# A macaron block on one core: the residual, the norm statistics and their roots one or two expert steps later

## The chip, the cores and the metric

The kernel runs on one core of a Trainium2 chip. The metric is the device time of one execution in microseconds (us); lower is better. The engines are TensorE (PE, its weight loads PEld), VectorE (DVE), ScalarE (ACT), GpSimd (POOL) and SyncE (SP), which issues all transfers.

## What is computed

The input x has 32 sequences of 256 tokens with 128 features, 8192 rows in all. `ffn` is a mixture of eight experts, two chosen for each token, plus a shared one; `attn` is causal attention with 16 heads of 8.

```python
def _swiglu(x, w1, w2, w3):
    return jax.nn.silu(x @ w1) * (x @ w3) @ w2
...
scores = softmax(x_flat @ router_w)
_, sel = top_k(scores + expert_bias[None, :], 2)
out_experts = sum over the two chosen e of scores[e] * _swiglu(x_flat, w1[e], w2[e], w3[e])
ffn(x) = _swiglu(x_flat, sw1, sw2, sw3) + out_experts
...
x = x + 0.5 * ffn(_layernorm(x))
x = x + attn(_layernorm(x))
x = x + 0.5 * ffn(_layernorm(x))
```

## The kernel before

**Stages.** x stays in SBUF for the whole kernel. `ffn_phase` runs as phase 0, then `attention_phase`, then `ffn_phase` as phase 1. Each handles the rows in 16 chunks of 512 rows (4 tiles of 128). Every engine has its own instruction stream, written out by hand in the order in which it is to run; the streams meet in semaphores, and each engine keeps its order.

**A chunk of an FFN phase** has 9 steps e: the shared expert is step 0, the routed ones are 1 to 8, all computed for all rows. Products are made of fp16 halves (hi and lo), three matmuls for each. In a step:

- TensorE, `up` (L547): 3 matmuls into bank `a` (w1) and 3 into bank `b` (w3), each 128x512. Then `down` (L563) of three steps back (LAG = 3): 12 matmuls of 128x128 into `y_b`. So the down of step 8 of a chunk stands behind the up of step 2 of the next. It waits for `h_hi` and `h_lo` of its step. The banks `a` and `b` are two each: the up of a step waits until DVE has read those of two steps before.
- ACT: `silu_a` (L635) turns `a` into silu(a), in place in PSUM (for step 0 into `silu_shared`). `split_h` (L643) makes `h_hi`, the fp16 copy of `h`, for the step before.
- DVE, `swiglu`: `prod` = silu(a) times the gates (L435), then `h` = prod times `b` (L445; L428 for step 0).
- POOL, `low_part` (L696): `h_lo` = h - h_hi.

**Beside it**, in the same streams, run the preparations of later chunks. On DVE these are the gates of the next chunk in 22 small steps (`gates`, placed by GATE_PLACES and GATES_BEGIN, two or three ahead of or behind an `h`), `split_x` (L345), the `residual` that adds the finished y to x (L450), `bn_stats` over the rows of chunk c + 3 (`stats`, L76) and the moments out of them (`norm_moments`, L83 and L85). The names the prediction calls the root are POOL's four small operations `root` = `norm_root` and `norm_shift` (L92, L94, L100, L103): they make rstd and shift out of the moments of chunk c + 3. ACT then makes the normed rows `xn` of that chunk in steps 0 and 1 of chunk c + 1 (`scale`, L609), two tiles behind the silu of each step and ahead of `split_h`; TensorE turns them in step 3. `has_norm` says which chunks there are to prepare: c + 3 below 18 in phase 0, which also prepares two for attention, below 16 in phase 1.

The order of one engine in a step is that of the function `chunk` of its block:

```python
for e in range(STEPS):
    low_part(c, e)
    ...
    if e == 6 and has_norm(c + 3):
        root(c + 3)
```

Of the kernel before, what the change touches and what calls it, by code (L numbers as in the profile page):

```python
# [55 lines left out]
def wait_count(eng, sem, value):  # L56

    if not isinstance(value, int) or value > 0:
        eng.wait_ge(sem, value)
# [5 lines left out]
def chunk_rows(x, c):  # L65

    first = (c - CHUNKS if isinstance(c, int) and c >= CHUNKS else c) * TILES
    return lambda t: x[:, first + t, :]


def norm_stats(dve, nc, c, rows, buf, step, scaled, tiles=range(TILES)):

    if tiles[0] == 0:
        wait_count(dve, scaled, c)
    for t in tiles:
        nc.vector.bn_stats(buf["stats"][:, t, :], rows(t)).then_inc(step, 1)  # L76


def norm_moments(dve, nc, c, buf, step):

    dve.wait_ge(step, c * LN_STEPS + TILES)

    nc.vector.memset(buf["spare"][:, :], 0.0)  # L83
    for t in range(TILES):
        nc.vector.bn_aggr(buf["moments"][:, t, :], buf["stats"][:, t, :]).then_inc(step, 1)  # L85


def norm_root(pool, nc, c, buf, step, rooted):


    pool.wait_ge(step, (c + 1) * LN_STEPS)
    nc.gpsimd.tensor_tensor(buf["var_eps"][:, :], buf["moments"][:, :, 1], buf["eps"][:, :], ALU.add).then_inc(rooted, 1)  # L92
    pool.wait_ge(rooted, 2 * c + 1)
    nc.gpsimd.tensor_tensor(buf["rstd"][:, :], buf["var_eps"][:, :], buf["power"][:, :], ALU.pow).then_inc(rooted, 1)  # L94


def norm_shift(pool, nc, n, c, buf, rooted, shifted):

    pool.wait_ge(rooted, 2 * c + 2)
    nc.gpsimd.tensor_tensor(buf["mean_root"][:, :], buf["moments"][:, :, 0], buf["rstd"][:, :],  # L100
                            ALU.mult).then_inc(shifted, 1)
    pool.wait_ge(shifted, 2 * n + 1)
    nc.gpsimd.tensor_scalar(buf["shift"][:, :], buf["mean_root"][:, :], -1.0, None, ALU.mult).then_inc(shifted, 1)  # L103
# [122 lines left out]
def ffn_phase(nc, x, consts, w, norms, phase, x_dram, out, gates_dram, prepare=None):  # L226

    with ExitStack() as ctx:  # L228
# [54 lines left out]
        def has_norm(c):  # L283
            return c < CHUNKS + 2 * more
# [45 lines left out]
        def _(dve):  # L330
            def stats(c, tiles=range(TILES)):
                if c >= CHUNKS:
                    dve.wait_ge(x_added, c - CHUNKS + 1)
                elif x_dram is not None:
                    dve.wait_ge(x_loaded[c % 2], (c // 2 + 1) * DMA)
                norm_stats(dve, nc, norm0 + c, chunk_rows(x, c), buf, ln_step, ln_done, tiles)

            def norm(c):
                stats(c)
                norm_moments(dve, nc, norm0 + c, buf, ln_step)  # L340


            def split_x(c):
                dve.wait_ge(xhi_done, c + 1 - made)
                nc.vector.tensor_tensor(xt_lo[turned(c)][:, :], turn_bank[:, :], xt_hi[turned(c)][:, :],  # L345
                                        ALU.subtract).then_inc(xlo_done, 1)
# [67 lines left out]
            def beside(c, e, place):  # L414
                at = GATE_PLACES_FIRST if c == 0 else GATE_PLACES
                if c + 1 < CHUNKS:
                    gates(c + 1, at[2 * e + place], at[2 * e + place + 1])
                if c + 2 < CHUNKS and (e, place) in GATES_BEGIN:
                    gates(c + 2, *GATES_BEGIN[e, place])

            def swiglu(c, e):
                n, k = c * STEPS + e, (c + e) % 2
                dve.wait_ge(silu_done, n + 1)
                if e == 0:
                    dve.wait_ge(b_done, n + 1)
                    wait_count(dve, hhi_done, n - 2)
                    wait_count(dve, hlo_done, n - 2)
                    nc.vector.tensor_tensor(h[e % 3][:, :], silu_shared[:, :], b_bank[k][:, :],  # L428
                                            ALU.mult).then_inc(h_done, 1)
                    return  # L430
                gated = c * EXPERTS + e - 1

                wait_count(dve, h_done, n - 1)
                dve.wait_ge(gate_loaded[e - 1], (c + 1) * DMA)
                nc.vector.tensor_tensor(prod[k][:, :], a_bank[k][:, :], gate_wide[c % 2][:, e - 1, :],  # L435
                                        ALU.mult).then_inc(prod_done, 1)

                beside(c, e, 0)

                dve.wait_ge(prod_done, gated + 1)  # L440
                dve.wait_ge(b_done, n + 1)

                wait_count(dve, hhi_done, n - 2)
                wait_count(dve, hlo_done, n - 2)
                nc.vector.tensor_tensor(h[e % 3][:, :], prod[k][:, :], b_bank[k][:, :], ALU.mult).then_inc(h_done, 1)  # L445

            def residual(c):
                dve.wait_ge(w2_done, (c + 1) * STEPS)
                rows = x[:, c * TILES:(c + 1) * TILES, :]
                nc.vector.scalar_tensor_tensor(rows, y_bank[c % 2][:, :].rearrange("p (t d) -> p t d", d=P), 0.5, rows,  # L450
                                               ALU.mult, ALU.add).then_inc(x_added, 1)

            def chunk(c):
                for e in range(STEPS):
                    swiglu(c, e)
                    if c == 0 and e == 0:
                        norm(2)
                    if e == 3 and c + 2 < CHUNKS + more:
                        split_x(c + 2)
                    if e == 2 and c > 0:  # L460
                        residual(c - 1)
                    if e in (4, 5) and has_norm(c + 3):
                        stats(c + 3, range(2 * e - 8, 2 * e - 6))
                    if e == 6 and has_norm(c + 3):
                        norm_moments(dve, nc, norm0 + c + 3, buf, ln_step)
                    beside(c, e, 1)

# [19 lines left out]
            for c in range(CHUNKS):  # L487
                chunk(c)
# [196 lines left out]
        @block.gpsimd  # L685
        def _(pool):
            def root(c):
                norm_root(pool, nc, norm0 + c, buf, ln_step, ln_rooted)
                norm_shift(pool, nc, c - 2 * made, norm0 + c, buf, ln_rooted, shifted)

            def low_part(c, e):
                n, k = c * STEPS + e, e % 3
                pool.wait_ge(hhi_done, n + 1)

                wait_count(pool, w2_done, n - 2)
                nc.gpsimd.tensor_tensor(h_lo[k][:, :], h[k][:, :], h_hi[k][:, :], ALU.subtract).then_inc(hlo_done, 1)  # L696

            def chunk(c):
                for e in range(STEPS):
                    low_part(c, e)  # L700
                    if c == 0 and e == 0:
                        root(2)
                    if e == 6 and has_norm(c + 3):
                        root(c + 3)

            if prepare:
                prepare.pool_consts(pool)
                prepare.wait_pool_tables(pool)
            if not made:
                root(0)  # L710
                root(1)
            if prepare:
                prepare.low(pool, nc.gpsimd, "w2")
            for c in range(CHUNKS):
                chunk(c)
# [627 lines left out]
```

## Time and profile before

| | |
|---|---|
| three runs, us | 1208.36, 1211.8, 1217.68 (median 1211.8) |
| the profiled execution, us | 1208.36 |
| its span, first to last instruction, us | 1205.8 |
| mean granted TensorE clock | 0.977 |
| PE busy, share of the span | 1106.7 us, 92% |
| DVE busy | 1001.9 us, 83% |
| ACT busy | 789.6 us, 65% |
| POOL busy | 562.8 us, 47% |

The profile comes from the one execution that took 1208.36 us. Busy times are sums over a span whose stages have different limits: phase 0 ends about 330 us after the start, attention about 890 us. What a change in one stage is worth is read in that stage. Waits are put down to the semaphore that came last.

### The profile page before, as it was taken

The page shows a single profiled execution, that of the slowest core. Times are in us where ns is not written, and L with a number is a line of the kernel's source. Part 1 is how long each engine was busy: PE and PEld are TensorE (multiplying, and loading weights), DVE is VectorE, ACT ScalarE, POOL GpSimd, SP SyncE. Part 2 cuts the span into 40 slices and gives each one's busy share as a digit, 9 for nine tenths or more (in the row PEclk, how much of TensorE's full clock was granted, in tenths as well). Part 3 has the DMA queues.
Part 4 walks back from the last instruction along what each step waited for, and adds up shares of the span by engine and source line. Part 5 has one row for each costly group of instructions (what it writes and reads, how often), then busy time and mean ns, then how long its engine had stood idle before and what let it go on. Part 6 is the DMA issues. An engine that isn't in the chain of part 4 may idle for free. (4 is left out here: it accounts for less than half of the span.)

```text
span 1205.8 us, 31981 instructions
## 1 busy us (share of the span) xinstructions
PE 1106.7 (92%) x11588; PEld 683.5 (57%) x11588; DVE 1001.9 (83%) x2589; ACT 789.6 (65%) x1545; POOL 562.8 (47%) x722
## 2 busy tenths in 40 slices
PE   2899999999979989989999989989979999999998
PEld 1566666666525555555555555555545666666665
DVE  5889899898767888888888888888858898898985
ACT  4676767767526676676766766676646767666664
POOL 2566666666503233333333323333325666666655
PEclk9899999999968999999999999999988999999999
DMA  4442443432200000000000000000004434435333
GB/s 127 152 158 86 155 135 105 141 110 104 71 1 1 2 2 2 1 2 2 2 2 2 2 2 2 1 2 2 2 2 142 154 109 136 132 110 158 117 123 97
DMA packets 59865, 80.11 MB, mean 66 GB/s; under 512 B 5568, under 2 KB 26944, under 8 KB 59712
## 3 DMA queue, kind: packets, MB, share of 16 engines
q1 hardware_dynamic: 59712, 78.08, 20.5%
q8 instruction: 95, 1.56, 0.5%
q14 instruction: 58, 0.48, 0.1%
HBM read 73.34 MB, written 4.72 MB: 65 GB/s over the span
## 5 line engine op out<-in xcount | busy, mean ns | idle before, releaser
L696 POOL TENSOR_TENSOR h_lo<-h,h_hi 128x512 f16<-128x512 f32 x288 | 333.2, 1157 | 234.6 <-ACT h_hi L643 232.5
L1256 POOL TENSOR_SCALAR_AFFINE_SELECT probs_at<-probs_at 128x512 f32<-128x512 f32 x256 | 156.3, 634 | 343.9 <-ACT probs_at L1214 343.9
L1136 DVE TENSOR_REDUCE neg_max_at<-score_at 128x2 f16<-128x512 f32 (+1 forms) x384 | 253.9, 690 | 69.9 <-PE score_at L966 64.6
L1214 ACT ACTIVATE probs_at<-prob_at 128x512 f32<-128x512 f32 x384 | 201.7, 599 | 78.3 <-PE prob_at L998 76.4
L635 ACT ACTIVATE a<-a 128x512 f32<-128x512 f32 x256 | 149.0, 582 | 130.5 <-PE a L547 125.6
L435 DVE TENSOR_TENSOR prod<-a,gate_wide 128x512 f32<-128x512 f32 x256 | 175.9, 687 | 48.2 <-ACT a L635 46.6
L563 PE MATMUL y_b<-w_hi,h_hi 128*128 128x128 f16 x1152 | 208.2, 219 | 2.6 <-POOL h_lo L696 2.6
L563 PE MATMUL y_b<-w_lo,h_hi 128*128 128x128 f16 x1152 | 208.1, 219 | 0.0
L563 PE MATMUL y_b<-w_hi,h_lo 128*128 128x128 f16 x1152 | 208.0, 219 | 0.0
L643 ACT ACTIVATE h_hi<-h 128x512 f16<-128x512 f32 x288 | 179.5, 623 | 17.4 <-DVE h L445 16.7
L445 DVE TENSOR_TENSOR h<-prod,b 128x512 f32<-128x512 f32 x256 | 174.4, 681 | 5.3 <-issue 0.4
L956 PE MATMUL score_at<-causal,ident_b 128*128 128x256 bf16 (+1 forms) x384 | 109.2, 319 | 34.2 <-DVE neg_max_at L1136 16.2
L966 PE MATMUL score_at<-k_pack_at,q_pack_at 32*128 32x128 f16 (+1 forms) x1024 | 131.8, 248 | 0.0
L563 PEld LDWEIGHTS y_b<-w_hi,h_hi 128*128 128x128 f16 x1152 | 112.9, 98 | 29.7 <-issue 3.1
L563 PEld LDWEIGHTS y_b<-w_lo,h_hi 128*128 128x128 f16 x1152 | 112.9, 98 | 26.8
L563 PEld LDWEIGHTS y_b<-w_hi,h_lo 128*128 128x128 f16 x1152 | 112.8, 98 | 0.0
L1038 PE MATMUL o_at<-probs_at,v_ones_at 128*32 128x256 f32 (+1 forms) x2048 | 110.9, 334 | 1.7 <-POOL probs_at L1256 1.7
L547 PE MATMUL a<-xt_hi,w_hi 128*128 128x512 f16 x288 | 110.4, 383 | 0.4 <-DVE prod L435 0.4
L547 PE MATMUL a<-xt_hi,w_lo 128*128 128x512 f16 x288 | 110.4, 383 | 0.0
L547 PE MATMUL a<-xt_lo,w_hi 128*128 128x512 f16 x288 | 110.2, 383 | 0.0
L547 PE MATMUL b<-xt_hi,w_hi 128*128 128x512 f16 x288 | 109.9, 382 | 0.0
L547 PE MATMUL b<-xt_hi,w_lo 128*128 128x512 f16 x288 | 109.9, 382 | 0.0
(139 smaller groups left out, 1960.0 us busy)
## 6 DMA issues: line engine op xcount, KB each, us to landing
gate_wide<-gate_rows SPq DMA_DIRECT2D x256, 256.0 KB, 5.4
x<-in_L_attn_x_dram SPq DMA_DIRECT2D x16, 256.0 KB, 6.1
out_dram<-x SPq DMA_DIRECT2D x16, 256.0 KB, 6.9
raw_w<-in_L_ffn_w_dram SPq DMA_DIRECT2D x3, 512.0 KB, 4.9
gate_rows<-gate_rows SPq DMA_DIRECT2D x32, 16.0 KB, 1.4
raw_w<-in_L_ffn_sw_dram SPq DMA_DIRECT2D x3, 64.0 KB, 3.6
raw_attn<-in_L_attn_W_Q_dram SPq DMA_DIRECT2D x1, 64.0 KB, 4.7
raw_attn<-in_L_attn_W_K_dram SPq DMA_DIRECT2D x1, 64.0 KB, 3.5
```

The source lines that it names most:

```text
L435: nc.vector.tensor_tensor(prod[k][:, :], a_bank[k][:, :], gate_wide[c % 2][:, e - 1, :], ALU.mult).then_inc(prod_done, 1)
L445: nc.vector.tensor_tensor(h[e % 3][:, :], prod[k][:, :], b_bank[k][:, :], ALU.mult).then_inc(h_done, 1)
L547: last = nc.tensor.matmul(dst[k][:, :], ws[:, e, :], xs[s][:, :], start=(i == 0), stop=(i == 2))
L563: last = nc.tensor.matmul(y[:, tile], hs[k][:, tile], ws[:, e, :], start=(e == 0 and t == 0 and i == 0), stop=(e == STEPS - 1 and t == TIL ...
L635: nc.scalar.activation(dst[:, :], a_bank[k][:, :], ACT.Silu).then_inc(silu_done, 1)
L643: nc.scalar.activation(h_hi[k][:, :], h[k][:, :], ACT.Copy).then_inc(hhi_done, 1)
L696: nc.gpsimd.tensor_tensor(h_lo[k][:, :], h[k][:, :], h_hi[k][:, :], ALU.subtract).then_inc(hlo_done, 1)
L966: last = nc.tensor.matmul(view[:, h, :], q_pack[slot][rows, groups[h], q0:q0 + P], k_pack[slot][rows, groups[h], first:first + keys], star ...
L1038: last = nc.tensor.matmul(o_bank[g * ROWS:(g + 1) * ROWS, t * P:SEQ], v_ones[slot][:, 2 * b + t, GROUPS * g + j, :], src, start=(t == 0), ...
L1136: nc.vector.tensor_reduce(dst, src, AX.X, ALU.max, negate=True).then_inc(max_done, 1)
L1214: nc.scalar.activation(probs[j % 2][:, i, :], prob_bank[i][:, :], ACT.Exp, scale=SCALE).then_inc(exp_done, 1)
L1256: nc.gpsimd.affine_select(out=p, in_=p, compare_op=ALU.is_ge, fill=0.0, base=0, pattern=[[0, GROUPS], [1, P]], channel_multiplier=-1).then ...
```

## The change

Four things move to later steps of the chunk, on DVE and on POOL; nothing is added or taken out, and TensorE, ACT and SP keep their order.

```diff
@@ DVE, chunk @@
-                    if e == 2 and c > 0:
+                    if e == 4 and c > 0:
                         residual(c - 1)
-                    if e in (4, 5) and has_norm(c + 3):
-                        stats(c + 3, range(2 * e - 8, 2 * e - 6))
-                    if e == 6 and has_norm(c + 3):
+                    if e in (5, 6) and has_norm(c + 3):
+                        stats(c + 3, range(2 * e - 10, 2 * e - 8))
+                    if e == 7 and has_norm(c + 3):
                         norm_moments(dve, nc, norm0 + c + 3, buf, ln_step)
                     beside(c, e, 1)
@@ POOL, chunk @@
-                    if e == 6 and has_norm(c + 3):
+                    if e == 7 and has_norm(c + 3):
                         root(c + 3)
```

DVE before the change, chunk 1 of phase 0, from the `h` of step 4 to the `prod` of step 8 (a number in a buffer's name is the phase):

```order
L445 TENSOR_TENSOR h_0<-prod_0,b_0 128x512
L76 BN_STATS stats<-x 128x6 x2
L435 TENSOR_TENSOR prod_0<-a_0,gate_wide_0 128x512
L445 TENSOR_TENSOR h_0<-prod_0,b_0 128x512
L76 BN_STATS stats<-x 128x6 x2
...
L83 MEMSET spare 128x1
L85 BN_AGGR moments<-stats 128x2 x4
L366 TENSOR_REDUCE peak<-r_b 128x4
L368 SCALAR_TENSOR_TENSOR z<-r_b,peak 128x32
L435 TENSOR_TENSOR prod_0<-a_0,gate_wide_0 128x512
L445 TENSOR_TENSOR h_0<-prod_0,b_0 128x512
L435 TENSOR_TENSOR prod_0<-a_0,gate_wide_0 128x512
```

The same stretch of DVE with the change:

```order
L445 TENSOR_TENSOR h_0<-prod_0,b_0 128x512
L450 SCALAR_TENSOR_TENSOR x<-y_b_0,x 128x512
L435 TENSOR_TENSOR prod_0<-a_0,gate_wide_0 128x512
L445 TENSOR_TENSOR h_0<-prod_0,b_0 128x512
L76 BN_STATS stats<-x 128x6 x2
...
L366 TENSOR_REDUCE peak<-r_b 128x4
L368 SCALAR_TENSOR_TENSOR z<-r_b,peak 128x32
L435 TENSOR_TENSOR prod_0<-a_0,gate_wide_0 128x512
L445 TENSOR_TENSOR h_0<-prod_0,b_0 128x512
L83 MEMSET spare 128x1
L85 BN_AGGR moments<-stats 128x2 x4
L435 TENSOR_TENSOR prod_0<-a_0,gate_wide_0 128x512
```

The residual has come in behind the `h` of step 4, the stats stand a step later, and the moments have moved from ahead of the `prod` and `h` of step 7 to behind them.

POOL before the change, from the start of phase 0's chunk 0 to the first root in the loop:

```order
L696 TENSOR_TENSOR h_lo_0<-h_0,h_hi_0 128x512 x6
L92 TENSOR_TENSOR var_eps<-moments,eps 128x4
L94 TENSOR_TENSOR rstd<-var_eps,power 128x4
L100 TENSOR_TENSOR mean_root<-moments,rstd 128x4
L103 TENSOR_SCALAR shift<-mean_root 128x4
L696 TENSOR_TENSOR h_lo_0<-h_0,h_hi_0 128x512 x9
```

POOL with the change:

```order
L696 TENSOR_TENSOR h_lo_0<-h_0,h_hi_0 128x512 x7
L92 TENSOR_TENSOR var_eps<-moments,eps 128x4
L94 TENSOR_TENSOR rstd<-var_eps,power 128x4
L100 TENSOR_TENSOR mean_root<-moments,rstd 128x4
L103 TENSOR_SCALAR shift<-mean_root 128x4
L696 TENSOR_TENSOR h_lo_0<-h_0,h_hi_0 128x512 x9
```

Each root now follows the `h_lo` of step 7 in place of that of step 6.

## Rows read from the trace of the kernel before

**Rows 1.** Busy time by engine in the steady stretches of both phases.

```profile
core 0: us, PE busy (x) PEld busy (x) DVE busy (x) ACT busy (x) POOL busy (x), PEclk, DMA share, GB/s
60.00:330.00 270.00, 267.83 (x2593) 176.23 (x2591) 241.19 (x705) 183.83 (x357) 174.06 (x188) 1.00 0.37 119
925.00:1200.00 275.00, 274.46 (x2645) 180.17 (x2644) 242.98 (x691) 185.72 (x359) 175.16 (x183) 1.00 0.40 124
```

**Rows 2.** Timeline of ACT from h_hi7: start, length, instruction, count, idle before.

```profile
1032.84 0.62 ACT L643 ACTIVATE h_hi<-h 128x512 f16<-128x512 f32 x1
1034.19 0.60 ACT L635 ACTIVATE silu_shared<-a 128x512 f32<-128x512 f32 x1 [0.73 <-PE a L547]
1034.68 0.87 ACT L609 ACTIVATE xn<-x,shift,rstd 128x128 f32<-128x128 f32 x2
1035.45 0.62 ACT L643 ACTIVATE h_hi<-h 128x512 f16<-128x512 f32 x1
1036.15 0.58 ACT L635 ACTIVATE a<-a 128x512 f32<-128x512 f32 x1
...
1052.72 0.60 ACT L635 ACTIVATE silu_shared<-a 128x512 f32<-128x512 f32 x1 [0.73 <-PE a L547]
```

**Rows 3.** Timeline of POOL: h_lo6, the root's last operation, h_lo8.

```profile
1031.45 1.15 POOL L696 TENSOR_TENSOR h_lo<-h,h_hi 128x512 f16<-128x512 f32 x1 [0.69 <-ACT h_hi L643]
...
1034.24 0.23 POOL L103 TENSOR_SCALAR shift<-mean_root 128x4 f32<-128x4 f32 x1
...
1036.15 1.16 POOL L696 TENSOR_TENSOR h_lo<-h,h_hi 128x512 f16<-128x512 f32 x1 [0.56 <-ACT h_hi L643]
```

**Rows 4.** Timeline around 905.6 us, where ACT sat waiting for shift.

```profile
905.62 0.23 POOL L103 TENSOR_SCALAR shift<-mean_root 128x4 f32<-128x4 f32 x1
...
905.89 0.49 ACT L609 ACTIVATE xn<-x,shift,rstd 128x128 f32<-128x128 f32 x1 [2.62 <-POOL shift L103]
```

**Rows 5.** Timeline of h4, h_hi4 and h_lo4, each waiting for the one before.

```profile
1045.00 0.69 DVE L445 TENSOR_TENSOR h<-prod,b 128x512 f32<-128x512 f32 x1
...
1045.72 0.63 ACT L643 ACTIVATE h_hi<-h 128x512 f16<-128x512 f32 x1 [0.24 <-DVE h L445]
...
1046.42 1.16 POOL L696 TENSOR_TENSOR h_lo<-h,h_hi 128x512 f16<-128x512 f32 x1 [1.33 <-ACT h_hi L643]
```

**Rows 6.** Timeline of TensorE: the first matmul of the down of step 8.

```profile
1038.57 0.22 PE L563 MATMUL y_b<-w_hi,h_hi 128*128 128x128 f16 x1
```

**Rows 7.** Timeline of DVE: prod1, h1, prod2, then h6, prod7, h7.

```profile
1036.77 0.69 DVE L435 TENSOR_TENSOR prod<-a,gate_wide 128x512 f32<-128x512 f32 x1 [0.87 <-ACT a L635]
...
1037.78 0.69 DVE L445 TENSOR_TENSOR h<-prod,b 128x512 f32<-128x512 f32 x1
...
1038.73 0.69 DVE L435 TENSOR_TENSOR prod<-a,gate_wide 128x512 f32<-128x512 f32 x1
...
1048.41 0.69 DVE L445 TENSOR_TENSOR h<-prod,b 128x512 f32<-128x512 f32 x1
...
1049.62 0.69 DVE L435 TENSOR_TENSOR prod<-a,gate_wide 128x512 f32<-128x512 f32 x1
1050.34 0.69 DVE L445 TENSOR_TENSOR h<-prod,b 128x512 f32<-128x512 f32 x1
```

**Rows 8.** DVE alone, busy time from prod1's start to h7's end.

```profile
1036.77:1051.02 14.25, 13.80 (x41) 1.00 0.19 51
```

**Rows 9.** The root's last operation, by phase: count, duration ns min/median/max, first to last start.

```profile
L103 POOL TENSOR_SCALAR shift<-mean_root x15: 227/228/229, 49.4 to 308.7; 128x4 f32<-128x4 f32 x15
...
L103 POOL TENSOR_SCALAR shift<-mean_root x13: 227/228/228, 923.1 to 1145.4; 128x4 f32<-128x4 f32 x13
```

**Rows 10.** Timeline of DVE at a stall without a semaphore, phase 0.

```profile
183.96 0.69 DVE L435 TENSOR_TENSOR prod<-a,gate_wide 128x512 f32<-128x512 f32 x1 [0.28 <-issue]
```

**Rows 11.** Busy time by engine between phase 0 and attention, columns as in rows 1.

```profile
330.00:335.00 5.00, 1.46 (x6) 0.52 (x6) 3.76 (x6) 0.34 (x1) 0.00 (x0) 0.99 0.00 0
335.00:345.00 10.00, 6.42 (x30) 2.45 (x31) 4.14 (x6) 6.28 (x11) 0.00 (x0) 0.50 0.00 0
```

## The prediction

> **What bounds the kernel now.** I read the busy table first, then the stretches of the two FFN phases, then the timeline of one seam between chunks, engine by engine. Over 60 to 330 us TensorE is busy 267.83 of 270.00 us and over 925 to 1200 us 274.46 of 275.00 us at full clock [rows 1]. So in both FFN phases it issues almost without a gap, and a chunk is as long as its matmuls: silu_shared, one per chunk, starts at 1034.19 us, and the next chunk's 18.53 us later at 1052.72 us [rows 2]. Two things follow. The change can give back only those gaps, 2.17 + 0.54 = 2.7 us. And it costs nothing until some helper comes later than TensorE needs it, so the slack of each helper must be read. The change moves work on DVE (VectorE) and POOL (GpSimd).
>
> Below, "step 8" is e = 8 of a chunk, and a number behind a name is its step: h_lo8 is the h_lo of step 8. All times come from the seam of two chunks at 1030 to 1052 us; the chunks repeat it to within some hundredths except three of the first phase.
>
> **The root on POOL.** norm_root and norm_shift turn the moments into rstd and shift, which ACT (ScalarE) needs for xn in steps 0 and 1 of the next chunk. Now they run right behind h_lo6 (start 1031.45), and shift starts at 1034.24 [rows 3]. From the start of the h_lo ahead of them to the start of shift is 1034.24 - 1031.45 = 2.79 us; where ACT sat waiting for shift, xn began 905.89 - 905.62 = 0.27 us after shift's start [rows 4]. ACT wants to start xn at 1034.68 [rows 2]; shift allows 1034.24 + 0.27 = 1034.51. The slack is 0.17 us.
>
> After the change the root stands behind h_lo7. h_hi7 starts at 1032.84 [rows 2], and an h_lo begins 0.70 us after the start of its h_hi when POOL is free (1045.72 to 1046.42, [rows 5]). So h_lo7 would start at 1033.54, shift at 1036.33, xn at 1036.60: 1.92 us late. ACT is in order, so behind the waiting xn stand h_hi8 and silu of step 1. h_hi8 starts 0.77 us after xn (1034.68 to 1035.45), thus at 1037.37, and h_lo8 at 1038.07 with 1.16 us to run, up to 1039.23. TensorE's down of step 8 starts at 1038.57 and nothing waited there, while h_lo8 now ends at 1036.15 + 1.16 = 1037.31 [rows 3, 6]. It had 1.2 us of slack (1.26 less some hundredths for the semaphore) and is asked for 1.92: a gap of 0.7 us. The rest of TensorE's inputs recover: silu1 comes at 1036.60 + 1.47 = 1038.07, prod1 0.62 later and 0.7 long, ready at 1039.4, and the matmuls that reuse its bank stand behind that down.
>
> **Why it costs more than 0.7 us.** That would be the price if the next root started from the same place relative to TensorE. It doesn't, as DVE has nothing left to catch up with. From prod1 at 1036.77 to h7 at 1050.34 DVE is in effect saturated: in the 14.25 us from the start of prod1 to the end of h7 it has 13.80 busy, 41 instructions, and the missing 0.45 us come to 0.01 for each [rows 7, 8]. If prod1 comes late, h7 comes late by as much, and h7 feeds the next root. So there is a loop from chunk to chunk, and I add it up from one xn to the next:
>
> - xn to silu1: 1036.15 - 1034.68 = 1.47 (two xn, h_hi8) [rows 2]
> - silu1 to prod1: 1036.77 - 1036.15 = 0.62 [rows 2, 7]
> - prod1 to h7: 1050.34 - 1036.77 = 13.57 [rows 7], less what leaves this stretch. Residual, split and both pairs of stats change places inside it and stay. The moments leave, as they now follow h7. From h6 to prod7 is 1049.62 - 1048.41 = 1.21 with moments and two gate steps; from h1 to prod2, with two gate steps alone, 1038.73 - 1037.78 = 0.95 [rows 7]. The moments are worth 0.26: 13.31
> - h7 to h_hi7: 0.72, when ACT is waiting (1045.00 to 1045.72) [rows 5]
> - h_hi7 to h_lo7: 0.70 [rows 5]
> - h_lo7 to shift 2.79, shift to xn 0.27 [rows 3, 4]
>
> The sum is 19.88 us. Before the change the loop did not close over h7 (h_lo6 was its way, a step earlier), and TensorE's 18.53 ruled. Now 19.88 is above 18.53, so each chunk takes the loop's time: 1.35 us more. TensorE is no longer the bound: it runs a chunk in 18.53 and waits 1.35 us of each 19.88 at the down of step 8 for h_lo8.
>
> **How many chunks.** The root in question runs 15 times in the first phase and 13 in the last [rows 9]. The first of each phase makes xn 1.92 late; each further one adds 1.35. At the end of a phase TensorE still has its 1.2 us of slack: phase 0 pays 1.92 + 14 x 1.35 - 1.2 = 19.6 us, phase 1 pays 1.92 + 12 x 1.35 - 1.2 = 16.9 us. Three chunks of the first phase lose about 0.3 us each on DVE to short stalls whose cause is no semaphore (0.28 us at 183.96, [rows 10]); TensorE hides them now, and in a closed loop they count: 0.9 us. Sum 37.4 us.
>
> **The other edits.** The residual two steps later is waited for by TensorE only a chunk on (y_bank has two buffers); its 0.68 us stays in the same saturated stretch: 0, between 0 and the 2.7 us of gain named above. Stats a step later wait for rows that were loaded or made long before: 0; what they cost is in the 13.31, and as no row shows them ahead of a gate step, I bound what the new neighbours change by the 0.26 of the moments, either way: 26 x 0.26 = 7 us. With the residual gone from step 2, the last gate step comes 0.6 us earlier relative to prod1, but prod1 itself comes later, so turning the gates is about even. No DMA is issued earlier or later on its queue.
>
> **Time.** The profiled execution took 1208.4 us with a span of 1205.8; with 37.4 it is 1245.8. Its own time is the lowest of the three runs (median 1211.8, which gives 1249). I take 1247.
>
> **A rule weighed.** A TensorE that is 99% busy in these stretches and a POOL that is busy 175.16 of 275.00 us, 64% [rows 1], would suggest that nothing on POOL matters. The Trainium skill has it so in "Perfetto Trace Analysis", Identifying the Most-Contended Engine: the engine of highest occupancy is the bottleneck and the one to optimize. By occupancy alone the sum here would be 0, since the change adds no instruction. I go by the order of instructions on POOL and ACT instead, whose slack is 0.17 us.
>
> **The rivals.**
>
> *No feedback, +21 us.* Each chunk pays only 0.7 us because DVE catches up between prod1 and h7: 28 x (1.92 - 1.2) = 20.2, plus the short stalls 0.9: 1229.5 on the profiled run, 1231 between it and the median. For it: DVE does idle at the seam, 0.87 us ahead of prod1 [rows 7]. Against: 13.80 of 14.25 us busy [rows 8]. Chance 0.14.
>
> *No cost, the other side.* Place: POOL's h_lo8 and the down of step 8. If xn came less than 1.2 us late, TensorE would not wait and the loop would not bind. That needs h_lo7 and the root to end 0.7 us earlier than my 2.79 + 0.27 has it. For it: the moments no longer lie ahead of h7, so h7 is 0.26 us earlier. Against: h_hi7 now starts after silu of step 8, on TensorE's pace, not on h7's, so that gift is not used at the first seam. What then remains is at best the 2.7 us of gaps: 1209 to 1212, a gain of 0.2%, not measurable. Chance 0.05; a gain over 1%, 0.01.
>
> *The clock falls.* Where TensorE was busy 1.46 of 5.00 us (330 to 335), the next 10 us were granted 0.50 [rows 11], its lower level, 1.2 GHz. If a gap of 1.3 us did so at each chunk and one step (1036.15 - 1034.19 = 1.96 us, [rows 2]) took twice its time, 28 x 1.96 = 55 us would come on top: 1302. Against: with one gap of 1.35 in 19.88 us TensorE stays busy 93% of the time. Chance 0.05.
>
> **How the numbers follow.** Forecast 0.75, no feedback 0.14, no cost 0.06 with the gain in it, clock 0.05. The forecast's own range is 37 -7/+8 us: below, the 7 of the new neighbours; above, those or a stall of 0.28 us in each chunk. The range must reach the no-feedback case: 1230 to 1260. What a measurement here tells from no change is about 1%, 12 us. Faster 0.01, same 0.05, slower 0.94.
>
> **What would show it.** Right: silu_shared 19.9 us apart in chunks 2 to 15 and 18.5 where no root is left (the last two chunks of phase 1); ACT waiting about 2 to 3 us for shift ahead of xn, 28 times; TensorE waiting 1.3 us for h_lo once per chunk; DVE idle ahead of prod1 growing from 0.87 to over 2 us and no idle from prod1 to h7. A period of 19.2 with idle time on DVE inside that stretch would be the first rival; 18.5 and no wait of TensorE, the second; a granted clock under 1.00 inside the phases, the third.

## The result and the profile after

The changed kernel takes 1245.4 us (median of 4 runs, 1240.5 to 1253.0) against 1210.1 (median of 4): a ratio of 1.028, 95% interval 1.024 to 1.033. It is slower, as forecast; the forecast was 1247 in a range of 1230 to 1260. The profiled execution took 1246.44 us, 38.1 more than that of before.

The page of the kernel after, its first lines and two of its groups:

```profile
span 1244.0 us, 31981 instructions
PE 1118.1 (90%) x11588; PEld 684.1 (55%) x11588; DVE 999.4 (80%) x2589; ACT 793.5 (64%) x1545; POOL 562.8 (45%) x722
...
DVE 12%; PE 6%; POOL 3%; issue 3%; ACT 2%; DVEq 0%; POOLq 0%; ACTq 0%
...
L563 PE MATMUL y_b<-w_hi,h_hi 128*128 128x128 f16 x1152 | 208.2, 219 | 30.2 <-POOL h_lo L696 30.2
```

No engine has more work: DVE, POOL and the weight loads are busy for nearly the same time as before. TensorE's 11.4 us more (1106.7 before) go with its longer time at the lower clock, of which below. The third line is the chain of work that ended last: before, TensorE held 24% of the span in it; now DVE has 12%, TensorE 6%, POOL 3%, ACT 2%. (The shares do not add up to the whole, as long chains are cut.) The fourth is the new wait: TensorE's `down` stands 30.2 us for `h_lo`, where it was 2.6 us.

The steady stretches of both phases, to be read against [rows 1]:

```profile
core 0: us, PE busy (x) PEld busy (x) DVE busy (x) ACT busy (x) POOL busy (x), PEclk, DMA share, GB/s
60.00:330.00 270.00, 256.12 (x2441) 165.29 (x2439) 226.42 (x676) 176.66 (x342) 164.18 (x179) 1.00 0.37 119
940.00:1215.00 275.00, 262.44 (x2506) 169.83 (x2505) 232.93 (x692) 180.11 (x347) 167.09 (x179) 1.00 0.38 119
```

TensorE now lacks 13.9 of 270 us and 12.6 of 275, at full clock in both. All other engines are less busy as well: everything waits for something.

One turn of the loop on ACT, from `h_hi7` to the next `xn`, the lines that answer to [rows 2]:

```profile
1023.95 0.63 ACT L643 ACTIVATE h_hi<-h 128x512 f16<-128x512 f32 x1 [0.27 <-DVE h L445]
1024.96 0.60 ACT L635 ACTIVATE silu_shared<-a 128x512 f32<-128x512 f32 x1 [0.38 <-PE a L547]
1027.71 0.88 ACT L609 ACTIVATE xn<-x,shift,rstd 128x128 f32<-128x128 f32 x2 [2.15 <-POOL shift L103]
1028.50 0.61 ACT L643 ACTIVATE h_hi<-h 128x512 f16<-128x512 f32 x1
1029.02 0.57 ACT L635 ACTIVATE a<-a 128x512 f32<-128x512 f32 x1
...
1044.65 0.60 ACT L635 ACTIVATE silu_shared<-a 128x512 f32<-128x512 f32 x1 [0.38 <-PE a L547]
1047.40 0.88 ACT L609 ACTIVATE xn<-x,shift,rstd 128x128 f32<-128x128 f32 x2 [2.15 <-POOL shift L103]
```

The two `xn` are 1047.40 - 1027.71 = 19.69 us apart, and so are the two `silu_shared`; in [rows 2] it was 18.53. Two idle times are marked. ACT sits 2.15 us ahead of `xn` for shift, and 0.27 us ahead of `h_hi7` for DVE's `h`. The second tells which engine closes the loop: `h_hi7` starts when DVE has made `h7`.

The same turn on DVE and on POOL (DVE's `prod1` and `h7`, then POOL's `h_lo7`, shift and `h_lo8`), against [rows 7] and [rows 3]:

```profile
1029.62 0.69 DVE L435 TENSOR_TENSOR prod<-a,gate_wide 128x512 f32<-128x512 f32 x1 [2.48 <-ACT a L635]
...
1042.92 0.69 DVE L445 TENSOR_TENSOR h<-prod,b 128x512 f32<-128x512 f32 x1
```

```profile
1024.66 1.16 POOL L696 TENSOR_TENSOR h_lo<-h,h_hi 128x512 f16<-128x512 f32 x1 [0.89 <-ACT h_hi L643]
...
1027.45 0.23 POOL L103 TENSOR_SCALAR shift<-mean_root 128x4 f32<-128x4 f32 x1
1029.19 1.16 POOL L696 TENSOR_TENSOR h_lo<-h,h_hi 128x512 f16<-128x512 f32 x1 [1.51 <-ACT h_hi L643]
```

and what TensorE waits for in it:

```profile
1030.50 0.22 PE L563 MATMUL y_b<-w_hi,h_hi 128*128 128x128 f16 x1 [0.99 <-POOL h_lo L696]
```

DVE idles 2.48 us ahead of `prod1` (0.87 in [rows 7]) and no more until `h7`. `h_lo8` ends at 1029.19 + 1.16 = 1030.35 and TensorE's `down` starts 0.15 us later. In the steady chunks it waits for POOL once per chunk and nowhere else.

**Where the 38.1 us of the profiled run are.** From the `silu_shared` of chunk 1 to that of chunk 15, phase 0 takes 275.7 us (49.34 to 325.06) against 259.2 before, and phase 1 273.4 us (946.56 to 1219.92) against 258.7. With the 1.2 us that TensorE still waits in chunk 15 of phase 0 that makes 16.55 + 14.63 + 1.2 = 32.4 us. The rest, 5.7 us, arises between the steady parts of the two phases, and goes with the granted clock there. The start of attention, in the kernel after and then in the one before (columns as above):

```profile
350.00:386.00 36.00, 27.96 (x121) 10.83 (x122) 20.98 (x33) 11.49 (x18) 1.23 (x2) 0.50 0.00 0
```

```profile
345.00:349.00 4.00, 3.48 (x22) 1.38 (x21) 3.37 (x5) 0.23 (x1) 0.00 (x0) 0.93 0.01 4
349.00:369.00 20.00, 18.24 (x86) 7.74 (x86) 12.92 (x21) 6.22 (x10) 1.23 (x2) 0.50 0.00 0
```

After, 36 us in one piece are granted 0.50, the 1.2 GHz level; before it is 20 us, behind 10 us more of which [rows 11] show, with a piece near full clock between them. The middle of attention, again after and then before:

```profile
550.00:655.00 105.00, 94.77 (x1140) 55.32 (x1138) 87.43 (x187) 73.61 (x146) 33.88 (x56) 1.00 0.01 2
655.70:662.50 6.80, 6.80 (x47) 3.58 (x47) 3.91 (x9) 2.53 (x5) 1.22 (x2) 0.50 0.00 0
799.10:802.50 3.40, 3.40 (x29) 1.73 (x29) 2.24 (x5) 1.52 (x4) 1.22 (x2) 0.51 0.00 0
```

```profile
380.00:880.00 500.00, 455.65 (x5523) 267.95 (x5524) 412.29 (x896) 346.97 (x691) 166.57 (x274) 1.00 0.01 2
```

The kernel before has full clock in all of it. The kernel after has two short stretches at the lower level, the first behind 105 us in which TensorE was busy 94.77 us at full clock. The 16 `v_ones_at` that ACT makes in attention tell what each stretch is worth. At the first the kernel after is 17.7 us behind (344.63 before, 362.32 after), at the second 18.6; between the ninth and the tenth the lag grows from 18.7 to 21.5, between the thirteenth and the fourteenth from 21.5 to 22.8, and at the `silu_shared` of chunk 1 of phase 1 it is 23.6. So the start of attention gives about 1 us of the rest, the two short stretches 2.8 and 1.3, and the way from attention into phase 1 0.8.

This varies from execution to execution. Of 21 executions of the changed kernel nine had a mean clock of 0.977, and they took 1240.5 to 1241.3 us; the other twelve had 0.962 to 0.972 and took 1244.8 to 1253.0. The kernel before took 1208.2 and 1208.5 at 0.977, 1219.2 at 0.965. At equal clock the change costs 1241.0 - 1208.3 = 32.7 us, close to the 32.4 of the two phases. The mean clock does not fix a time to better than a few us (one execution of the kernel before took 1206.9 at 0.974, another 1212.7), so the 32.4 of the traces is the firmer number.

### The profile page after: what moved, and what is told of

The parts are those of the page before. It is cut to its first block and busy times, and to the rows that moved or that the text cites. A ratio compares the mean times of both kernels' runs of the same rounds, so it can differ in the third digit from the quotient of the medians.

```text
span 1244.0 us, 31981 instructions
## 1 busy us (share of the span) xinstructions
PE 1118.1 (90%) x11588; PEld 684.1 (55%) x11588; DVE 999.4 (80%) x2589; ACT 793.5 (64%) x1545; POOL 562.8 (45%) x722
## 3 DMA queue, kind: packets, MB, share of 16 engines
q1 hardware_dynamic: 59712, 78.08, 19.7%
## 5 line engine op out<-in xcount | busy, mean ns | idle before, releaser
L563 PE MATMUL y_b<-w_hi,h_hi 128*128 128x128 f16 x1152 | 208.2, 219 | 30.2 <-POOL h_lo L696 30.2
L547 PE MATMUL b<-xt_lo,w_hi 128*128 128x512 f16 x288 | 110.1, 382 | 0.0
```

Of the source, the lines that this page charges most:

```text
L547: last = nc.tensor.matmul(dst[k][:, :], ws[:, e, :], xs[s][:, :], start=(i == 0), stop=(i == 2))
L563: last = nc.tensor.matmul(y[:, tile], hs[k][:, tile], ws[:, e, :], start=(e == 0 and t == 0 and i == 0), stop=(e == STEPS - 1 and t == TIL ...
```

## The experiments

The theory: from one `xn` to the next runs a loop over ACT, DVE's saturated stretch, and POOL's root; in the changed kernel it is longer than TensorE's chunk and sets the period. The rivals: each chunk pays only what the slack of `h_lo8` does not hold, and DVE plays no part; or the moves on DVE make the cost. Each kernel's period, the distance of two `silu_shared` in the steady part, can be read to 0.01 us, and in the steady part of both phases the clock was 1.00 in every kernel here, so it decides where the times are blurred by it.

**The root alone.** Before, with only POOL's line changed:

```diff
-                    if e == 6 and has_norm(c + 3):
+                    if e == 7 and has_norm(c + 3):
                         root(c + 3)
```

> Before, with POOL's root alone moved behind h_lo7; DVE keeps its order, so the moments stay ahead of h7. Theory (the loop xn - silu1 - prod1 - h7 - h_hi7 - h_lo7 - root - xn, closed over DVE's saturated stretch): that stretch keeps the moments' 0.27 us, so the loop is 19.69 + 0.27 = 19.96 us, the period of silu_shared 19.96 us and the time 26 x 0.27 = 7 us above the changed kernel, about 1248 at a mean clock of 0.977. Rival (no feedback, each chunk pays only what h_lo8's slack does not hold): the period is 18.53 + 0.7 = 19.2 us and the time about 1229. Second rival (the DVE moves carry the cost): 18.53 us and 1208.

Measured 1256.7 us (median of 4, 1252.1 to 1263.9; ratio 1.037, 1.032 to 1.042). Two `xn`, and DVE's `prod1` and `h7`:

```profile
1022.42 0.88 ACT L609 ACTIVATE xn<-x,shift,rstd 128x128 f32<-128x128 f32 x2 [1.97 <-POOL shift L103]
...
1042.39 0.88 ACT L609 ACTIVATE xn<-x,shift,rstd 128x128 f32<-128x128 f32 x2 [1.98 <-POOL shift L103]
```

```profile
1024.33 0.69 DVE L435 TENSOR_TENSOR prod<-a,gate_wide 128x512 f32<-128x512 f32 x1 [2.76 <-ACT a L635]
...
1037.89 0.69 DVE L445 TENSOR_TENSOR h<-prod,b 128x512 f32<-128x512 f32 x1
```

The period is 19.97 us and the stretch from `prod1` to `h7` 13.56, where it is 13.30 with the change: 0.26 us of DVE work in the stretch, 0.28 us of period. The expected period was 19.96. The run at the highest clock, 0.974, took 1252.1; the theory had 1248 at 0.977, and no execution got that clock, so the time alone confirms only the direction. So the root carries the whole cost, and the moments' move takes a fifth of it back.

**The DVE moves alone.** The changed kernel with `root(c + 3)` at `e == 6` again.

> The changed kernel with POOL's root put back behind h_lo6, DVE's moves kept. Theory: the root now waits for moments that come behind h7, and its loop is xn to silu1 1.30, to prod1 0.61, to h7 13.29, h7 to the last moments 0.99, to shift 1.75, to xn 0.27: 18.2 us, below TensorE's 18.53. So TensorE rules again: period 18.53 us, time within 1% of before (1208 to 1212), and the later residual, stats and moments cost nothing. Rival (the DVE moves make the cost): a period of 19 us or more and 1220 or more.

Measured 1212.4 us (median of 10; before, beside it, 1213.0 in 19 runs; ratio 1.000, 0.997 to 1.003). Two `silu_shared` of it are 18.53 us apart, and the `xn` behind the first does not wait for shift:

```profile
1019.31 0.60 ACT L635 ACTIVATE silu_shared<-a 128x512 f32<-128x512 f32 x1 [0.73 <-PE a L547]
1019.81 0.88 ACT L609 ACTIVATE xn<-x,shift,rstd 128x128 f32<-128x128 f32 x2
...
1037.84 0.60 ACT L635 ACTIVATE silu_shared<-a 128x512 f32<-128x512 f32 x1 [0.73 <-PE a L547]
```

TensorE does not wait for `h_lo` either. The later residual, stats and moments cost nothing by themselves. The second rival falls.

**ACT's xn a step later.** The root stays late; ACT asks for it later.

```diff
-                    if e < 2 and c > 0 and has_norm(c + 2):
-                        scale(c + 2, range(2 * e, 2 * e + 2))
+                    if e in (1, 2) and c > 0 and has_norm(c + 2):
+                        scale(c + 2, range(2 * e - 2, 2 * e))
```

> The changed kernel with ACT's xn of steps 0 and 1 made in steps 1 and 2, behind silu1, for all chunks but the first. Theory: silu1 and h_hi8 no longer stand behind the wait for shift; the loop goes over silu2 and prod2 and is 19.69 - 1.96 = 17.7 us, below 18.53. Period 18.53 us, TensorE waits no more for h_lo8, time 1208 to 1214, although the root is as late as in the changed kernel. Rival (h_lo8 behind the late root on POOL is what costs): TensorE still waits at the down of step 8 and the time stays above 1225.

Measured 1215.6 us (median of 10; ratio 1.002, 1.000 to 1.005), 1.6 us above the range expected; the period is the expected one. The seam on ACT, then on POOL:

```profile
1038.88 0.60 ACT L635 ACTIVATE silu_shared<-a 128x512 f32<-128x512 f32 x1 [0.73 <-PE a L547]
1039.37 0.62 ACT L643 ACTIVATE h_hi<-h 128x512 f16<-128x512 f32 x1
1040.84 0.58 ACT L635 ACTIVATE a<-a 128x512 f32<-128x512 f32 x1 [0.85 <-PE a L547]
1041.34 0.87 ACT L609 ACTIVATE xn<-x,shift,rstd 128x128 f32<-128x128 f32 x2
```

```profile
1041.03 0.23 POOL L103 TENSOR_SCALAR shift<-mean_root 128x4 f32<-128x4 f32 x1
1041.22 1.16 POOL L696 TENSOR_TENSOR h_lo<-h,h_hi 128x512 f16<-128x512 f32 x1
```

Shift starts 2.15 us behind the start of `silu_shared`; before it was 0.05 ([rows 2], [rows 3]). That is as late as at the first seam of the changed kernel (51.49 - 49.34 = 2.15), `h_lo8` stands right behind it on POOL, and yet the period is 18.53 us, and neither ACT waits for shift nor TensorE for `h_lo`. POOL's lateness costs nothing by itself; it costs through ACT's in-order queue, in which `h_hi8` and `silu1` stood behind the wait for shift. This run frees both at once and does not tell their shares.

**The residual where DVE idles.** The changed kernel with `residual(c - 1)` at `e == 8`.

> The changed kernel with the residual in step 8 instead of step 4, where DVE idles at the seam. Theory: the stretch from prod1 to h7 is 0.60 us shorter, the loop 19.69 - 0.60 = 19.09 us, the period 19.09, and the time 26 x 0.60 = 16 us below the changed kernel, about 1225 at a mean clock of 0.977. Rival (no feedback; the price is set by POOL and ACT at the seam alone): the period stays 19.69 and the time 1241.

Measured 1240.8 us (median of 4; 1231.0 at a clock of 0.976, the others at 0.964 to 0.966; ratio 1.021, 1.016 to 1.027). The median meets the rival's 1241 by chance, as three of the four got the lower clocks. Its period is 19.34 us: neither 19.09 nor 19.69. Both numbers were wrong, and the rows say why. ACT at the end of a chunk and at the seam, then TensorE's `down` of step 8 and ACT at the end of the next chunk:

```profile
1023.27 0.58 ACT L635 ACTIVATE a<-a 128x512 f32<-128x512 f32 x1 [0.85 <-PE a L547]
1023.77 0.20 ACT L622 ACTIVATE r_b<-z 128x32 f32<-128x32 f32 x1
1023.88 0.62 ACT L643 ACTIVATE h_hi<-h 128x512 f16<-128x512 f32 x1
1025.24 0.60 ACT L635 ACTIVATE silu_shared<-a 128x512 f32<-128x512 f32 x1 [0.73 <-PE a L547]
1027.65 0.88 ACT L609 ACTIVATE xn<-x,shift,rstd 128x128 f32<-128x128 f32 x2 [1.81 <-POOL shift L103]
```

```profile
1030.43 0.22 PE L563 MATMUL y_b<-w_hi,h_hi 128*128 128x128 f16 x1 [0.65 <-POOL h_lo L696]
...
1042.62 0.58 ACT L635 ACTIVATE a<-a 128x512 f32<-128x512 f32 x1 [0.85 <-PE a L547]
...
1043.23 0.62 ACT L643 ACTIVATE h_hi<-h 128x512 f16<-128x512 f32 x1
```

DVE's stretch did shrink by the full 0.60 us, to 12.69 (1029.56 to 1042.25). But `h_hi7` no longer waits for `h7`; it follows silu8 and the small silu of the gates without a gap, and silu8 waits for TensorE. So there is a second loop, over TensorE, which the first had hidden: `h_hi7` to `h_lo7` 0.70, to shift 2.80, to `xn` 0.27, to `h_hi8` 0.78, to `h_lo8` 0.70, to the `down` of step 8 1.30, and from there TensorE's own work up to silu8 and `h_hi7`, 12.18 + 0.61. That is 19.34.

**Two further tests of two loops.** A term that only one loop has, and one that both have. First, on top of the residual in step 8, ACT's small silu of the gates behind `h_hi7` instead of ahead of it:

```diff
-                    if e == 8 and c + 2 < CHUNKS:
-                        silu_z(c + 2)
...
                     if e > 0:
                         split_h(c, e - 1)
                     elif c > 0:
                         split_h(c - 1, STEPS - 1)
+                    if e == 8 and c + 2 < CHUNKS:
+                        silu_z(c + 2)
```

> The kernel with the residual in step 8, and on ACT the small silu of the gates (silu_z) of step 8 moved behind h_hi7 and not ahead of it. Theory of a second loop over TensorE (h_hi7 0.70, h_lo7 2.80, shift 0.27, xn 0.78, h_hi8 0.70, h_lo8 1.30, down8 12.18, silu8 0.61 back to h_hi7 = 19.34 us, the period measured with the residual in step 8): silu_z is 0.12 us of the last term, so the period is 19.22 us. Rival (19.34 comes from DVE, whose stretch is then 12.69 long but whose h7 is waited for): the period stays 19.34, as nothing on DVE changes.

Measured 1228.7 us (2 runs at a clock of 0.976; ratio 1.011, 1.007 to 1.015) and a period of 19.22 (two `silu_shared` at 1011.74 and 1030.96). Nothing changed on DVE.

Second, a shorter root on the changed kernel itself. It leaves out the factor -1, so `xn` gets mean times rstd added where it should be taken off:

```diff
-    nc.gpsimd.tensor_tensor(buf["mean_root"][:, :], buf["moments"][:, :, 0], buf["rstd"][:, :],
+    nc.gpsimd.tensor_tensor(buf["shift"][:, :], buf["moments"][:, :, 0], buf["rstd"][:, :],
                             ALU.mult).then_inc(shifted, 1)
-    pool.wait_ge(shifted, 2 * n + 1)
-    nc.gpsimd.tensor_scalar(buf["shift"][:, :], buf["mean_root"][:, :], -1.0, None, ALU.mult).then_inc(shifted, 1)
...
-                act.wait_ge(shifted, 2 * (c - 2 * made) + 2)
+                act.wait_ge(shifted, c - 2 * made + 1)
```

> The changed kernel with one of the root's four operations left out: the factor -1 of shift, so that xn has mean x rstd added where it should be taken off. L100 writes shift directly. The root is shorter by one start to start, 0.28 us. Theory of two loops, both of which go over the root: DVE's 19.69 - 0.28 = 19.41 us is the period of silu_shared (TensorE's loop would be 19.34 - 0.28 = 19.06 and hides), the time 26 x 0.28 = 7 us below the changed kernel, about 1234 at a mean clock of 0.977. Rival (POOL's root is not on the bounding path): 19.69 and 1241.

Measured 1238.4 us (2 runs, 1232.8 at a clock of 0.975 and 1243.9 at 0.962). Its period:

```profile
1009.37 0.88 ACT L607 ACTIVATE xn<-x,shift,rstd 128x128 f32<-128x128 f32 x2 [1.82 <-POOL shift L100]
...
1028.72 0.88 ACT L607 ACTIVATE xn<-x,shift,rstd 128x128 f32<-128x128 f32 x2 [1.82 <-POOL shift L100]
```

19.35 us, 0.34 less than 19.69; I had said 0.28 less. Its `h_lo7` starts at 1026.00 and shift at 1028.48: 2.48 us against 2.79 in the changed kernel, and `xn` follows 0.24 us behind shift where it was 0.26. So the way from `h_lo7` to `xn` did become shorter by 0.33.

**Both edits at once,** on top of the residual in step 8.

> Both at once on the kernel with the residual in step 8: silu_z behind h_hi7, and the factor -1 of shift left out (xn has mean x rstd added). Theory of two loops: TensorE's 19.34 - 0.12 - 0.28 = 18.94 us, DVE's 19.69 - 0.60 - 0.28 = 18.81; the period is the longer, 18.94, and the time 26 x 0.75 = 19 us below the changed kernel, about 1222 at a mean clock of 0.977. Rival (the terms do not add): anything over 19.1 us.

```profile
1011.86 0.88 ACT L607 ACTIVATE xn<-x,shift,rstd 128x128 f32<-128x128 f32 x2 [1.34 <-POOL shift L100]
...
1030.72 0.88 ACT L607 ACTIVATE xn<-x,shift,rstd 128x128 f32<-128x128 f32 x2 [1.34 <-POOL shift L100]
```

18.86 us where 18.94 was expected, and 1227.5 us in time (median of 6; 1222.4 at 0.972; ratio 1.011, 1.007 to 1.015). With the root's true 0.33 the loop over TensorE is 19.34 - 0.12 - 0.33 = 18.89. The terms add to within 0.03 us. No kernel tried is faster than the one before; two have its period, as TensorE's 18.53 us are all that is left to reach.

| kernel | root behind | period, us | time, us |
|---|---|---|---|
| before | h_lo6 | 18.53 | 1207 to 1219 |
| DVE moves alone | h_lo6 | 18.53 | 1212.4 |
| changed, xn a step later | h_lo7 | 18.53 | 1215.6 |
| residual in 8, silu_z behind, short root | h_lo7 | 18.86 | 1227.5 |
| residual in 8, silu_z behind | h_lo7 | 19.22 | 1228.7 |
| residual in 8 | h_lo7 | 19.34 | 1240.8 |
| changed, short root | h_lo7 | 19.35 | 1238.4 |
| changed | h_lo7 | 19.69 | 1245.4 |
| root alone | h_lo7 | 19.97 | 1256.7 |

The times of two to four runs lean on the clocks they happened to get; the periods do not.

## Why the prediction held, and where it did not

- **What bounds.** TensorE without gaps at 18.53 us a chunk, so that only lateness counts: held, and the two kernels in which ACT does not wait for the root run at 18.53 again.
- **The first seam, xn 1.92 late.** It came at 51.75 in place of 49.82: 1.93.
- **The loop of 19.88 us.** Six of its seven terms measured within 0.02 us of the forecast: silu1 to `prod1` 0.60, `prod1` to `h7` 13.30 (forecast 13.31, so the moments were worth the 0.26), `h7` to `h_hi7` 0.72, to `h_lo7` 0.71, to shift 2.79, to `xn` 0.26. One term was mis-sized: **"xn to silu1: 1.47"** is 1029.02 - 1027.71 = 1.31. In [rows 2] silu1 has no idle time noted and I took the distance for ACT's work. It stood there at 1036.15, exactly one TensorE step of 1.96 us behind `silu_shared`: it began when its matmuls were done, and 0.16 us of the 1.47 were that wait, too short to be listed. Freed of it, the loop is 19.69. A row of TensorE before settles it: the last matmul into `a` starts 0.41 us ahead of silu1, and that of step 0 (1033.77) 0.42 us ahead of `silu_shared`, which waits for it in [rows 2].

```profile
1035.74 0.38 PE L547 MATMUL a<-xt_lo,w_hi 128*128 128x512 f16 x1
```

- **The sum.** The loop was 0.19 us too long in each of 26 turns, 4.9 us. Of the three short stalls on DVE that the trace of before has, two came and lengthened a turn by 0.36 each (20.05 from one `xn` to the next), against 0.9 us forecast. So the two phases were put at 37.4 us and cost 32.4, 32.7 at equal clock. That the median came within 2 us of 1247 is luck: 1208.4 + 32.7 is 1241, and the other 4 us come from the lower clocks that many executions got, for which the forecast had only the step from 1245.8 to 1247 in it.
- **The rival without feedback.** Its reason (DVE catches up between `prod1` and `h7`) is wrong: DVE has no idle time there. Its size, 18.53 + 0.7 = 19.2, was near something real that I did not name, the loop over TensorE at 19.34. "TensorE is no longer the bound" was true by a margin of 0.35 us only, and so the residual in step 8 bought 0.35 us where I expected 0.60. Of the 1.16 us a chunk, 0.81 would be paid without DVE.
- **The rule weighed.** By the occupancy that the Trainium skill takes to identify the bottleneck engine ("Perfetto Trace Analysis", Identifying the Most-Contended Engine) the cost here would have been 0. The measurement decides against it: POOL's busy time is the same 562.8 us before and after, 47% and 45% of the span, and 33 us hang on where four of its small operations stand.
- **The other rivals.** No cost: only when ACT's wait is taken away too. The clock: 1.00 in both steady phases, with a gap of 1.2 us in every 19.7; the gaps did not lower it. The forecast's reason, that TensorE stays busy 93% of the time, is weaker than it looks: in attention the clock fell to 0.50 at 655.7 us behind a stretch with 90% busy.
- **The signs to look for.** A period of 19.9 was 19.7; TensorE's gap 1.3 was 1.16 (19.69 - 18.53; the idle time in its row is 0.99); ACT's wait 2.15 and DVE's 2.48 were as said. One was wrong in the small: chunk 14 of phase 1, the last whose length two `silu_shared` give, takes 17.79 us, not 18.5 (before as well); it prepares no later chunk.

## What to carry to other kernels

Before moving a small operation to a later place on an engine with time to spare, look up who asks for its result, how much earlier it is ready now (here 0.17 us), and above all what stands behind the one who asks on that engine: the wait is paid by the whole in-order queue. If what stands behind feeds the operation again a chunk later, add up the loop; a loop longer than the bottleneck's period is the new period, and a distance between two instructions is only a term of it after you have asked whether the second was waiting. Look for the second-longest loop as well, for it says how much a mend of the first can give.

## What was not expected of the hardware

- The same program, with the same order of instructions, was granted different clocks from run to run, in attention and at its ends (the profiled run of the kernel after fell to the lower level twice in the middle of attention, that of the kernel before not once, and that with `xn` a step later, at the period of before, once: 0.51 from 637.4 to 644.2 us): mean clocks of 0.962 to 0.977 over 21 executions, and 1240.5 to 1253.0 us with them. The kernel before shows the same, 0.965 to 0.977 and 1206.9 to 1219.2 us over 19. Why an execution gets the one or the other was not tried and stays open; it is a spread of 1% that no edit here made.
- Stalls of DVE without a semaphore, of 0.2 to 0.4 us, come in chunks 8 and 11 of phase 0 in all the kernels in which I looked (before, changed and the first four experiments), and in chunk 9 too in the two whose order on DVE is that of before. TensorE's slack hides them before; in the changed kernel's loop, which has no slack, two show in the period (20.05 in place of 19.69).
